# One weight piece per group moved to GpSimd, and the order of small steps changed, in a linear and sliding attention kernel

## What was changed

The aux pieces go behind the four pieces of their group in the ring's order. Piece 3 of groups 2 to 7 gets its low part from GpSimd, started when the queries of the group's preceding odd step are projected (`q_done`); the aux pieces follow on GpSimd one step later. The high parts of piece 0, piece 1 and the aux pieces are placed elsewhere in ScalarE's queue. In odd steps ScalarE copies the transposes (`tc`) ahead of the exponentials of the queries (`qe`); in even steps VectorE does the masked sum (`ptm`) ahead of the low halves of the transposes (`tl`).

```diff
 PIECES = []
 for g in range(KVH):
-    own = [("w", g, i) for i in range(PAIRS)]
-    aux = AUX[(g - 2) * AUX_PER_GROUP:(g - 1) * AUX_PER_GROUP] if g > 1 else []
-    PIECES += own[:2] + aux + own[2:]
+    PIECES += [("w", g, i) for i in range(PAIRS)] + (AUX[(g - 2) * AUX_PER_GROUP:(g - 1) * AUX_PER_GROUP] if g > 1 else [])
 SPLIT_BY = {a: k + 1 for k, a in enumerate(PIECES)}
-POOLED = [a[0] != "w" or a[1] == 0 for a in PIECES]
+POOLED = [a[0] != "w" or a[1] == 0 or (a[1] > 1 and a[2] == PAIRS - 1) for a in PIECES]
...
-            [("qe", 0), ("tc", 1), ("o", 2), ("se", 1)],
+            [("tc", 1), ("qe", 0), ("o", 2), ("se", 1)],
...
-        run([("kr", None), ("tl", 1), ("ptm", 2), ("qm", 0), ("sm", 1), ("qr", 0), ("kd", None), ("qd", 0), ("sp", 1)],
+        run([("kr", None), ("ptm", 2), ("tl", 1), ("qm", 0), ("sm", 1), ("qr", 0), ("kd", None), ("qd", 0), ("sp", 1)],
...
-            aux = list(range(w[1] + 1, w[2]))
-            highs.update({(n - 1, "tc"): w[:1], (n - 1, "se"): w[1:2], (n, "kg"): aux, (n, "se"): w[2:]})
-            lows.update({(n - 1, "sm"): w[:1], (n, "kr"): w[1:2], (n, "sp"): w[2:3], (n + 1, "qm"): w[3:]})
-            aside += [(n, k) for k in aux]
+            aux = [k for k in range(w[-1] + 1, w[-1] + 1 + AUX_PER_GROUP) if k < len(PIECES) and PIECES[k][0] != "w"]
+            highs.update({(n - 1, "o"): w[:1], (n, "kg"): w[1:2], (n, "se"): w[2:], (n + 1, "qe"): aux})
+            lows.update({(n - 1, "sm"): w[:1], (n, "kr"): w[1:2], (n, "sp"): w[2:3]})
+            aside += [(n + 1, w[3])] + [(n + 2, k) for k in aux]
```

## The computation

```
h = layernorm(tok);  q = h @ Wq;  k = h @ Wk;  v = h @ Wv       # 1024 wide; 32 query heads, 8 key heads of 128
o_lin = gla_scan(softmax(q), softmax(k), v, log_sigmoid(k)/16)  # decayed linear attention
y     = sliding_window_attn(rope(q), rope(k), v)                # causal within the 64 tokens of a sequence here
tok  += bf16(0.5*y + 0.5*o_lin) @ Wo
```

## Baseline

| | before |
|---|---|
| time, median of 3 runs | 365.46 us (365.23 to 365.57) |
| the profiled execution: time, span of the slowest core | 365.88 us, 364.1 us |
| TensorE busy in 137 to 158 us | 19.76 of 21.00 us |
| VectorE busy in 137 to 158 us | 18.12 us |
| ScalarE busy in 137 to 158 us | 18.42 us |
| GpSimd busy in 137 to 158 us | 4.22 us |
| granted TensorE clock there | 1.00 |

### One profiled run, no edit

The page is one execution under the profiler, slowest core; times in us unless marked ns, Lnnn a source line. Parts: engine busy times, 40 slices in busy tenths (PEclk is TensorE's granted clock), DMA queues, the critical chain, the costliest instruction groups (busy, mean ns, idle before and its releaser), DMA issues. The chain is left out here.

```text
span 364.1 us, 5832 instructions; the slowest of 8 cores (358.2 to 364.1 us)
## 1 busy us (share of the span) xinstructions
PE 297.3 (82%) x2030; PEld 177.1 (49%) x2030; DVE 276.4 (76%) x486; ACT 219.1 (60%) x547; POOL 67.5 (19%) x41
## 2 busy tenths in 40 slices
PE   0025435899989999999999999999668999999896
PEld 0024334656637556566475665665323444445452
DVE  6999986756889888898897988977766575646541
ACT  4614915935795978977969778576666255502100
POOL 6476693000040120400402100000000000003100
PEclk9999956689999999999999999999989989999999
DMA  6900067090275484663744740193064999000011
GB/s 125 319 18 3 0 142 206 9 263 21 88 184 194 117 246 112 213 234 95 235 141 154 228 144 0 52 294 117 2 231 132 321 320 343 39 0 2 0 43 74
DMA packets 10253, 49.71 MB, mean 137 GB/s; under 512 B 1520, under 2 KB 2160, under 8 KB 8176
## 3 DMA queue, kind: packets, MB, share of 16 engines
q1 hardware_dynamic: 10080, 49.29, 44.0%
q10 hardware_dynamic: 144, 0.04, 0.1%
HBM read 48.28 MB, written 1.05 MB: 135 GB/s over the span
## 5 line engine op out<-in xcount | busy, mean ns | idle before, releaser
L639 PE MATMUL bank<-group,x_high 128*128 128x256 f16 (+1 forms) x256 | 85.1, 333 | 1.8 <-DVE x_low L452 1.8
L640 PE MATMUL bank<-group,x_high 128*128 128x256 bf16 (+1 forms) x256 | 85.0, 332 | 0.0
L641 PE MATMUL bank<-group,x_low 128*128 128x256 f16 (+1 forms) x256 | 84.9, 332 | 0.0
L967 PE MATMUL bank<-group,oT 128*128 128x512 f16 (+1 forms) x256 | 61.1, 401 | 1.4 <-DVE group L560 1.4
L509 DVE TENSOR_TENSOR group<-stage,group 128x1536 bf16<-128x1536 f32 x28 | 48.8, 1750 | 0.3 <-ACT group L499 0.3
L220 PE MATMUL bank<-base_parts,work 64*64 64x64 f32 x256 | 14.7, 312 | 40.6 <-DVE base_parts L300 40.6
L499 ACT ACTIVATE group<-stage 128x1536 f16<-128x1536 f32 x32 | 46.7, 1509 | 0.0
L967 PEld LDWEIGHTS bank<-group,oT 128*128 128x128 bf16 x256 | 25.7, 102 | 35.2 <-issue 16.8
L759 ACT ACTIVATE work<-bank,work 128x128 f32<-128x128 f32 x64 | 22.6, 366 | 27.3 <-issue 15.3
L560 DVE TENSOR_TENSOR group<-stage,group 128x2048 bf16<-128x2048 f32 x12 | 27.4, 2288 | 11.5 <-ACT group L555 11.4
L639 PEld LDWEIGHTS bank<-group,x_high 128*128 128x128 f16 x256 | 25.4, 99 | 20.4 <-issue 8.4
(11 more groups left out here) (179 smaller groups left out, 555.8 us busy)
## 6 DMA issues: line engine op xcount, KB each, us to landing
stage<-in_wqkv SPq DMA_DIRECT2D x32, 768.0 KB, 5.2
stage<-in_wo SPq DMA_DIRECT2D x12, 1024.0 KB, 7.6
stage<-in_base SPq DMA_DIRECT2D x8, 512.0 KB, 3.7
work<-in_wo SPq DMA_DIRECT2D x4, 1024.0 KB, 14.0
out_rows<-h_rows SPq DMA_DIRECT2D x4, 256.0 KB, 2.4
stage<-in_ag SPq DMA_DIRECT2D x1, 544.0 KB, 8.2
bias<-in_base_b SPq DMA_DIRECT2D x1, 512.0 KB, 12.6
stage<-in_lb SPq DMA_DIRECT2D x1, 512.0 KB, 3.3
```

Source lines behind the costliest of these rows:

```text
L639: mm(out, xh[:, c, tok], wv[0], start=(c == 0), stop=False, skip_group_check=True)
L640: mm(out, xh[:, c, tok], wv[1], start=False, stop=False, skip_group_check=True)
L641: last = mm(out, xl[:, c, tok], wv[0], start=False, stop=(c == KC - 1), skip_group_check=True)
L967: last = nc.tensor.matmul(Y[t][y][:], m.oT[:, t, head, :], w, start=(head == 0 and part == 0), stop=(head == HEADS - 1 and part == 1))
```

## On the chip

New time over old: 1.081, so slower.

The changed kernel takes 394.89 us (median; 394.38 to 396.56) against 365.51 us before: ratio 1.081, 95% interval 1.078 to 1.085. It is slower by 29.4 us. The profiled execution has 394.8 us on its slowest core (core 3), against 364.1 us.

A forecast was written before the change was run, and what follows sets the result against it. TensorE was taken to set the pace; 365.5 us before, plus 6.5 us (1.3 us net in each of five groups) for piece 3 and 0.5 us for the output weights, gave 372.5 us, range 366.5 to 377 us.

The forecast's parts named there:

- The direction and the mechanism: Whole kernel: slower (chance 0.79), as piece 3 of groups 3 to 7 waits for slots the aux pieces free late.
- the landing time of piece 3's load: Ring slot load for piece 3, issued at 154.1 us: 3.5 to 4.6 us to landing, there at about 158.2.
- the prediction's own sum: Piece 3's chain: landed 158.2, copied 159.7, subtracted 163.2, wanted by TensorE at 161.50, so a wait of about 1.7 us.
- The reordered queues: ScalarE's and VectorE's queues: odd steps' 0.4 us per group goes, little of the even steps' 5.1 us wait goes.
- The subtraction on GpSimd: Piece 3's low part on GpSimd: 3.4 us after ScalarE's copy, ending at 163.2 us in the pictured group.
- The forecast for the other side: Every load lands in 3.5 us, wait about 1 us in five groups, 7.6 us of waits go: about 363 us; faster 0.13.

## Looking back

### Why the prediction was wrong

The main cause of the 29.4 us is the order in which the four staging slots are freed. With the aux pieces (weights of the output layers) behind their group's four pieces, pieces 2 and 3 of the next group are loaded only when GpSimd has subtracted the aux pieces, after the next even step's queries; ScalarE then waits 25.0 us for loads that it never waited for before, and TensorE 24.7 us for piece 3, in 6 waits of up to 6.1 us. With the aux pieces put back in their old place, and piece 3 still on GpSimd, the wait for piece 3 was 2.6 us, and cores with a granted clock of at least 0.94 were 0.2 to 0.5% slower than in the kernel before. With the new order kept, but the aux pieces subtracted earlier, right behind piece 3, the wait for piece 3 was 0.9 us on the core that was read; that core still took 371.7 us, against a mean of 359.0 us before, as TensorE now waited 13.8 us for the masked sum instead.

- The direction and the mechanism were right. The prediction named the slots held by the aux pieces, the loads issued 2.1 us apart, and the chain load, copy, subtraction, projection of piece 3. Each of these steps is in the trace.
- The step that failed first is the landing time of piece 3's load. The prediction took 3.5 to 4.6 us, the shortest and the median of a row that mixes all loads of the kernel before, and had TensorE wait 1.7 us per group; the waits were 3.7 to 6.1 us, 4.9 us on average. The right figure stood in the trace of before: the very load that the prediction placed at 154.1 us took 5.6 us there, and the second of each two loads that take the aux pieces' slots 5.5 to 8.9 us, 6.2 us on average over all cores. Piece 3's load in the changed kernel took 4.6 to 8.1 us, 6.3 us on average, so it did not become slower; it was misread. With 6.2 us the prediction's own sum gives a wait of about 3.7 us (an estimate).
- The rest of the wait is small shifts. In one group of the slowest core, piece 3 is there 11.9 us after GpSimd starts on the aux pieces (predicted 8.3), 7.6 us of that its load; GpSimd starts 0.47 us after the copy (predicted 0) and takes 3.10 us (predicted 3.4); and TensorE comes to the piece after 10.9 us (predicted 11.6), as it no longer waits for the mask on the way. These add up to a wait of 6.1 us. The aux loads that run right behind piece 3's are a small part of its landing time: with them held back until piece 3 had landed, its load still took 5.6 us on average.
- A term was missing altogether. TensorE's clock fell to 0.50 in or just behind each of the five long waits, for 3.4 to 6.1 us of work, which costs 12.8 us in the span. With 36 matmuls put into each wait the clock stayed at 1.00, and about 9 us came back, by the mean span of cores with an undisturbed clock, taken across two chips. The prediction counted waits at full speed only. The Trainium skill, "TensorE: Matmul & The Clock Gate", Part 1, says that an idle array drops to half of its full clock and that activity lifts it again. The traces agree: 0.50 behind the waits, 1.00 with the waits filled.
- The reordered queues were judged about right, as the kernel with the aux pieces put back shows. The prediction said that the 2.5 us of the odd steps' score products would go, and little of the even steps' 5.1 us before the mask, as the low halves of the transposes move behind the masked sum. There the odd steps' waits were gone and the mask's fell to 0.4 us, but 3.7 us came at the even steps' score products, which wait for the low halves: the reordering saves some 3.5 of 7.6 us, and the subtraction on GpSimd takes 2.6 of these. In the changed kernel only 0.8 us of all these waits was left in 95 to 240 us; that its waits for piece 3 give VectorE the time for them is likely, but not shown.
- The subtraction on GpSimd was sized about right: 3.1 to 3.6 us (predicted 3.4), and 0.43 us of waiting per group in which nothing else delays it. As part of the late chain it costs more: with piece 3 back on VectorE and the new order kept, the kernel took 383.4 us against 363.2 us, ratio 1.055 in place of 1.081.
- The forecast for the other side, both waits gone and loads in 3.5 us, did not come: the waits nearly went, but in 125 to 240 us the shortest load of the changed kernel took 4.3 us on the profiled core.

### What to carry to other kernels

In a ring of staging slots, what matters for a piece is when the piece that many places ahead of it lets go of the slot; moving slow or deferred pieces in the order delays pieces that look unrelated. When a change puts a load on the critical path, take its time from the loads that already stand in the same place and traffic, and their slow end, since the slowest core sets the time: here a median over all loads said 4.6 us where those loads took 5.5 us and more. A wait of some microseconds on TensorE is to be priced with the half-speed work behind it: here 24.7 us of waits brought 12.8 us more.

### What the hardware showed beside it

In these traces GpSimd and VectorE hinder each other only in some operations. In the run in which GpSimd subtracted the two aux pieces right behind piece 3 (4.67 us, against 4.22 us in the kernel before), VectorE's L843, which adds two tiles of SBUF, took 2.41 us and not 0.69 us, and the four L854, with two SBUF inputs, 2.80 us and not 1.14 us. In the kernel before, L841 and L842, which take one input from a PSUM bank, run inside GpSimd's aux work (149.87 to 154.09 us) at 152.78 and 153.39 us and keep their usual 0.69 and 0.68 us; L845 (L843 after) starts at 154.10 us, when that work is just done. The Trainium skill, "SBUF — State Buffer", section "Who interferes with whom", says that a VectorE instruction with two SBUF inputs contends with a GpSimd instruction that reads SBUF, and one with at most one such input, outside VectorE's two-port modes, does not. The traces agree: 1.7 us are lost in each of the two with SBUF inputs, and nothing in those with a PSUM input.
